# Four-layer transformer stack on one core: row turning moved later in three softmax layers, the far bias of the fourth layer's maxima computed on VectorE

### Which function is being tuned?

```python
energy = einsum('bhqd,bhkd->bhqk', q, k)
rel = clip(pos[:, None] - pos[None, :] + (N - 1), 0, bias_table.shape[0] - 1)
energy = energy + bias_table[rel].transpose(2, 0, 1)[None]
att = softmax(energy / (sqrt(C) * temp), axis=-1)
out = einsum('bhqk,bhkd->bhqd', att, v) ...@ Wp + bp
scores0 = x[:, 0, :] @ Wr + br; idx = top_k(scores0, 2)      # two experts per batch
h = gelu(einsum('bsd,bkde->bkse', x, W1[idx]) + b1[idx])     # then W2, mean of the two
```

### What does the change do?

It has three parts. (1) In all softmax layers the turning, copying and sending of the maxima's rows stands 1.2 steps later in the list, and turning and dividing of attended heads one step later. (2) The DMA issuer sends the expansion of a batch behind a row DMA of the batch before: in the two causal layers the second half waits until three rows have landed, in the fourth layer both halves until two have. (3) In the fourth layer the three far bias matmuls of the maxima go. VectorE takes the maximum of the plain blocks, and for the first two query blocks a second instruction (`tensor_tensor_reduce`) adds the turned bias, `L.tilt`, to the far blocks and takes their maximum; the turned bias is made once per launch by 32 transposes and eight copies. That layer's preparation of a batch stands 6 steps sooner, its ring of probabilities has 8 places where it had 16, and the two expert activations stand side by side, the second expert's in the other ring's bank.

```diff
--- before.py
+++ after.py
@@ -23,6 +23,7 @@
 KROWS = NPART * NPART * HD
 KMAX = P - NPART
 TABLE_PARTS = 8
+LOWEST = float(np.finfo(np.float32).min)
 LN_EPS = 1e-05
 E0, F0, TOP0 = 16, 512, 4
 E1, F1 = 8, 512
@@ -250,6 +251,7 @@
             L.MX, L.ST = mx_banks, st_banks
             L.PR = p_ring
             L.copies = copies
+            L.behind_row = {0: 2} if biased else {1: 3}
             L.sorted, L.routed = None, []
             used[0] = 0
             L.w = {k: carve([P, D]) for k in ("q", "k", "v", "o")}
@@ -483,6 +485,9 @@
             q_rows = L.qd.rearrange("d i (o h) t -> o (d i) h t", o=1)
             for half in range(HALVES):
                 heads = slice(half * H // HALVES, (half + 1) * H // HALVES)
+                if not first and half in L.behind_row:
+                    settle(sp)
+                    sp.wait_ge(L.nmrow.sem, L.nmrow.at(whole(b.index - 1), 16 * L.behind_row[half]))
                 sp.dma_start(copy_of(L.Kx, b)[0:KROWS, heads, :], k_rows[:, :, heads, :].rearrange(
                     "r o h t -> r o (h t)").to_broadcast([NPART * HD, NPART, H * T // HALVES])).then_inc(L.kx[half].sem, 16)
                 sp.dma_start(copy_of(L.Qx, b)[0:KROWS, heads, :], q_rows[:, :, heads, :].rearrange(
@@ -508,18 +513,9 @@
             pe.wait_ge(L.mx_free.sem, L.mx_free.at(START, n + 1 - len(L.MX)))
             for k, j in enumerate(heads):
                 h = g * HG + j
-                far = L.biased and q < 2
                 ins = pe.matmul(mx[:, k * w:(k + 1) * w], Qx[0:KMAX, h, q * P:(q + 1) * P],
-                                Kx[0:KMAX, h, 0:w], start=(k == 0 or not L.causal), stop=not (L.causal or far),
+                                Kx[0:KMAX, h, 0:w], start=(k == 0 or not L.causal), stop=not L.causal,
                                 skip_group_check=L.causal)
-                if far and q == 0:
-                    pe.matmul(mx[:, 2 * P:3 * P], L.bias[:, h, P:2 * P], ident[:],
-                              start=False, stop=False)
-                    ins = pe.matmul(mx[:, 3 * P:4 * P], L.bias[:, h, 0:P], ident[:],
-                                    start=False, stop=True)
-                if far and q == 1:
-                    ins = pe.matmul(mx[:, 3 * P:4 * P], L.bias[:, h, P:2 * P], ident[:],
-                                    start=False, stop=True)
             if L.causal:
                 n_heads = len(heads)
                 edge = mx[:, 0:n_heads * w].rearrange("p (j k) -> p j k", k=w)[:, :, q * P:(q + 1) * P]
@@ -533,14 +529,24 @@
             w = (q + 1) * P if L.causal else T
             mx = L.MX[n % len(L.MX)]
             dve.wait_ge(L.mx_full.sem, L.mx_full.at(START, n + 1))
-            dve.reduce_max(L.mx[:, g % 2, q, heads[0]:heads[-1] + 1],
-                           mx[:, 0:w * len(heads)].rearrange("p (j k) -> p j k", k=w),
-                           AX.X).then_inc(L.mx_free.sem, 1)
+            far = (2 - q) * P if L.biased and q < 2 else 0
+            ins = dve.reduce_max(L.mx[:, g % 2, q, heads[0]:heads[-1] + 1],
+                                 mx[:, 0:w * len(heads) - far].rearrange("p (j k) -> p j k", k=w - far), AX.X)
+            if far:
+                j = heads[0]
+                dve.wait_ge(L.mx_free.sem, L.mx_free.at(START, n))
+                settle(dve)
+                ins = dve.tensor_tensor_reduce(
+                    out=L.shifted[:, 0:far], in0=mx[:, w - far:w], in1=L.tilt[:, g * HG + j, 0:far], scale=1.0,
+                    scalar=LOWEST, op0=ALU.add, op1=ALU.max, accum_out=L.mx_far[:, g % 2, q, j:j + 1])
+            ins.then_inc(L.mx_free.sem, 1)
             if i < len(L.maxes) - 1:
                 return
 
             dve.wait_ge(L.mx_free.sem, L.mx_free.at(START, n + 1))
             m, nm = L.mx[:, g % 2], L.nm[:, g % 2]
+            if L.biased:
+                link(dve, L, dve.tensor_tensor(m[:, 0:2, :], m[:, 0:2, :], L.mx_far[:, g % 2], ALU.max))
             link(dve, L, dve.tensor_scalar(nm[:, :, 0, :], m, -1.0, None, ALU.mult))
             link(dve, L, dve.scalar_tensor_tensor(out=L.mr[:], in0=m, scalar=-1.0, in1=nm[:, :, 0, :],
                                                   op0=ALU.mult, op1=ALU.subtract))
@@ -765,11 +771,11 @@
                         done += len(sub)
                         steps.append((begin + done - 1 + LAG + 0.5, "attend", g, k, b))
                     end = begin + S - 1 + LAG
-                    steps += [(begin - LAST_MAX + 2.0, "max_rows", g, 0, b),
-                              (begin - LAST_MAX + 2.6, "copy_rows", g, 0, b),
-                              (begin - LAST_MAX + 2.9, "send_rows", g, 0, b),
-                              (end + 2.2, "attended", g, 0, b), (end + 4.6, "turn", g, 0, b),
-                              (end + 5.4, "divide", g, 0, b)]
+                    steps += [(begin - LAST_MAX + 3.2, "max_rows", g, 0, b),
+                              (begin - LAST_MAX + 3.8, "copy_rows", g, 0, b),
+                              (begin - LAST_MAX + 4.1, "send_rows", g, 0, b),
+                              (end + 2.2, "attended", g, 0, b), (end + 5.6, "turn", g, 0, b),
+                              (end + 6.4, "divide", g, 0, b)]
                 steps += [(n * NG * S + at, what, 0, i, b) for at, what, i in own(n)]
             L.steps_in_time = sorted(steps, key=lambda step: step[0])
             maxes = [(b.index, g, i) for _, what, g, i, b in L.steps_in_time if what == "max"]
@@ -1087,7 +1093,7 @@
                     (-38.0, "q", 0), (-37.3, "split_q", 0), (-36.0, "v", 0), (-35.2, "add_v", 0),
                     (-34.0, "logit", 0), (-33.2, "gate0", 0), (-32.2, "gate_exp", 0), (-31.5, "gate1", 0),
                     (-29.6, "gate2", 0), (-25.6, "rank", 0), (-24.7, "slots", 0), (-23.0, "gates", 0),
-                    (47.2, "turn_att", 0), (47.9, "copy_att", 0), (49.2, "out", 0), (50.0, "add_out", 0)]
+                    (48.2, "turn_att", 0), (48.9, "copy_att", 0), (50.2, "out", 0), (51.0, "add_out", 0)]
             lay_out(L, own)
             END = whole(NBATCH - 1)
 
@@ -1900,10 +1906,10 @@
                     (-38.0, "q", 0), (-37.3, "split_q", 0), (-36.0, "v", 0), (-35.2, "add_v", 0),
                     (-34.0, "hidden", 0), (-33.3, "relu", 0), (-32.4, "hidden", 1), (-31.7, "relu", 1)] + [
                     step for e in range(E2) for step in (
-                        (-30.0 + 1.6 * e, "rebuild", e), (-29.4 + 1.6 * e, "differ", e), (-28.5 + 1.6 * e, "square", e))] + [
-                    (-15.5, "loss", 0), (-14.6, "choose", 0),
-                    (37.0, "a", 0), (37.7, "copy_a", 0),
-                    (47.2, "turn_att", 0), (47.9, "copy_att", 0), (49.2, "out", 0), (50.2, "add_out", 0)]
+                        (-31.0 + 1.6 * e, "rebuild", e), (-30.3 + 1.6 * e, "differ", e), (-29.4 + 1.6 * e, "square", e))] + [
+                    (-15.2, "loss", 0), (-14.4, "choose", 0),
+                    (39.0, "a", 0), (39.7, "copy_a", 0),
+                    (48.2, "turn_att", 0), (48.9, "copy_att", 0), (50.4, "out", 0), (51.4, "add_out", 0)]
             lay_out(L, own)
 
             def sp_prog(sp):
@@ -2076,12 +2082,15 @@
 
 
         def layer3():
-            L = attention_plan(3, False, ["xnT", "k", "q", "v", "merit"],
-                               ["pt0", "pt1", "h0", "h1", "pt2", "pt3", "mix", "aT", "out"],
-                               [bank[3], bank[4], bank[7]], [bank[5], bank[6]], 16, None, True, copies=NHALF)
+            L = attention_plan(3, False, ["xnT", "k", "q", "v", "merit", "h1"],
+                               ["pt0", "pt1", "h0", "pt2", "pt3", "mix", "aT", "out"],
+                               [bank[3], bank[4], bank[7]], [bank[5], bank[6]], 8, None, True, copies=NHALF)
             s = lambda name, k, before=0: Signal(sem(f"{name}3"), k, before)
             L.scale = carve([P, 1])
             L.bias = carve([P, H, HANKEL])
+            L.tilt = carve([P, H, HANKEL])
+            L.shifted = carve([P, HANKEL])
+            L.mx_far = carve([P, 2, 2, HG])
 
             L.hankel = L.probs[:, 0:H * HANKEL // T, :].rearrange("p a (c i) -> p (a c) i", i=HANKEL)
             L.table = carve([H, 384])
@@ -2108,15 +2117,15 @@
 
 
             def own(n):
-                start = [(-54.0, "loaded", 0), (-30.0, "bias", 0)] if n == 0 else []
+                start = [(-59.5, "loaded", 0), (-30.0, "bias", 0)] if n == 0 else []
                 return start + [
-                    (-60.0, "center", 0), (-57.0, "scale", 0), (-55.0, "norm", 0), (-54.3, "copy_norm", 0),
-                    (-53.0, "k", 0), (-52.2, "split_k", 0), (-50.4, "split_k_rest", 0),
-                    (-51.0, "q", 0), (-50.3, "split_q", 0), (-48.5, "v", 0), (-47.7, "add_v", 0),
-                    (-46.5, "choice", 0), (-45.7, "choose", 0),
-                    (39.0, "hidden", 0), (39.7, "gelu", 0), (43.8, "hidden", 1), (44.5, "gelu", 1),
```

(21 more changed lines are left out.)

### Where does the old version spend its time?

The page is one execution under the profiler, slowest core; times in us unless marked ns, Lnnn a source line. Parts: engine busy times, 40 slices in busy tenths (PEclk is TensorE's granted clock), DMA queues, the critical chain, the costliest instruction groups (busy, mean ns, idle before and its releaser), DMA issues. The chain is left out here.

```text
span 2963.2 us, 46471 instructions
## 1 busy us (share of the span) xinstructions
PE 2524.5 (85%) x16466; PEld 1580.4 (53%) x16466; DVE 1544.2 (52%) x3816; ACT 1329.3 (45%) x2462; POOL 590.1 (20%) x594
## 2 busy tenths in 40 slices
PE   3688888799994899999995788888877999999997
PEld 2344444488884466666894344444444555555553
DVE  6466666511112356555534566666645666666652
ACT  0344444444443432333131355555542666665665
POOL 3433223100002654552002211111001000000000
PEclk9798999999997799999997799999988999999999
DMA  3212222167774100000362211111112111111011
GB/s 111 72 58 64 74 71 71 60 194 206 213 210 136 29 25 20 25 26 8 102 192 84 74 44 52 53 54 55 45 37 60 39 44 49 49 49 39 29 37 30
DMA packets 132374, 214.13 MB, mean 72 GB/s; under 512 B 22664, under 2 KB 91824, under 8 KB 125232
## 3 DMA queue, kind: packets, MB, share of 16 engines
q1 hardware_dynamic: 119024, 186.88, 21.7%
q0 software_dynamic: 10240, 20.99, 2.4%
q10 hardware_dynamic: 2880, 3.28, 0.4%
HBM read 158.50 MB, written 51.40 MB: 71 GB/s over the span
## 5 line engine op out<-in xcount | busy, mean ns | idle before, releaser
L536 DVE TENSOR_REDUCE arena<-bank 128x1 f32<-128x512 f32 (+3 forms) x1216 | 778.1, 658 | 582.9 <-PE bank L526 273.6
L602 ACT ACTIVATE arena<-bank 128x512 f32<-128x512 f32 x640 | 373.7, 598 | 452.4 <-PE bank L592 369.9
L580 PE MATMUL bank<-arena 128*128 128x512 bf16 (+3 forms) x1536 | 448.1, 334 | 88.2 <-ACT arena L602 52.9
L512 PE MATMUL bank<-arena 125*128 125x512 bf16 (+3 forms) x1536 | 467.5, 340 | 33.3 <-DMA arena<-q_parts 25.7
L602 ACT ACTIVATE arena<-bank,arena 128x512 f32<-128x512 f32 x512 | 337.5, 688 | 235.2 <-PE bank L580 85.9
L617 PE MATMUL bank<-arena 128*32 128x512 f32 (+3 forms) x3072 | 330.1, 517 | 0.9 <-ACT arena L602 0.8
L580 PEld LDWEIGHTS bank<-arena 128*128 128x128 bf16 x1536 | 137.9, 100 | 320.2 <-ACT arena L602 178.9
L935 POOL DMA_INDIRECT back_rows<-sorted_out,back_now x160 | 154.6, 966 | 502.0 <-issue 226.9
L512 PEld LDWEIGHTS bank<-arena 125*128 125x128 bf16 x1536 | 142.0, 101 | 158.2 <-DVE arena L536 62.9
L1173 ACT ACTIVATE arena<-bank,arena 128x256 f32<-128x256 f32 x320 | 131.9, 471 | 162.0 <-PE bank L1223 162.0
L1019 PE MATMUL bank<-arena 128*128 128x128 f32 x1664 | 202.5, 275 | 0.2 <-ACT arena L1173 0.2
(11 more groups left out here) (250 smaller groups left out, 3771.5 us busy)
## 6 DMA issues: line engine op xcount, KB each, us to landing
arena<-k_parts SPq DMA_DIRECT2D x48, 576.0 KB
arena<-q_parts SPq DMA_DIRECT2D x48, 576.0 KB
arena<-in_L_ffn_w SPq DMA_DIRECT2D x80, 320.0 KB, 3.6
arena<-in_L_ffn_w SPq DMA_DIRECT2D x80, 258.0 KB, 3.0
arena<-sorted_in SPq DMA_DIRECT2D x104, 128.0 KB, 2.6
sorted_out<-arena SPq DMA_DIRECT2D x104, 128.0 KB, 3.5
arena<-in_L_ffn_w SPq DMA_DIRECT2D x24, 512.0 KB, 3.8
k_parts<-arena SPq DMA_DIRECT2D x24, 384.0 KB
```

Of the source, the lines that this page charges most:

```text
L512: ins = pe.matmul(mx[:, k * w:(k + 1) * w], Qx[0:KMAX, h, q * P:(q + 1) * P], Kx[0:KMAX, h, 0:w], start=(k == 0 or not L.causal), stop=not ...
L536: dve.reduce_max(L.mx[:, g % 2, q, heads[0]:heads[-1] + 1], mx[:, 0:w * len(heads)].rearrange("p (j k) -> p j k", k=w), AX.X).then_inc(L.m ...
L580: ins = pe.matmul(st[:, c:c + w], Kx[:, h, kb * P:(kb + 1) * P], Qx[:, h, T - w:T], start=(c == 0), stop=not (L.causal or far), skip_group ...
L602: act.activation(L.probs[:, n % L.PR, 0:w], st[:, 0:w], ACT.Exp, scale=L.scale).then_inc(L.st_free.sem, 1)
```

### What were the times without the change?

| what | value |
|---|---|
| profiled execution, own time | 2965.01 us |
| its span | 2963.2 us |
| PE / DVE / ACT / POOL busy | 85% / 52% / 45% / 20% |
| fourth layer, 2300 to 2400 us: PE, DVE, ACT busy | 94.11, 62.15, 62.32 us of 100 |
| its granted TensorE clock there | 1.00 |
| first layer, 300 to 400 us: PE, DVE, ACT busy; clock | 83.34, 63.42, 44.91 us; 0.90 |
| third layer, 1800 to 1900 us: PE, DVE, ACT busy; clock | 87.51, 63.80, 50.12 us; 0.95 |
| one batch of the fourth layer (row of the chain to the same row, 2438.89 to 2525.32) | 86.4 us |

### What happened to the run time?

Run time went down by 2.5%.

The kernel after takes 2890.14 us (median of nine runs, 2882.87 to 2903.26) where the kernel before takes 2966.49 (ten runs). The ratio is 0.9746, with a 95% interval of 0.9722 to 0.9769: 2.5% faster, about 76 us. The prediction was 2903 us.

A forecast was written before the change was run, and what follows sets the result against it. The prediction took TensorE to set the fourth layer's pace, busy 94.11 of 100 us. From 2973 us it subtracted 56 for the fourth layer and 14 for the causal layers, giving 2903 us, range 2870 to 2940.

The forecast's parts named there:

- Causal layers: Causal layers: turning 1.2 steps later removes much of TensorE's 14.8 and 29.3 us waits, part returns before scores; 14 us gained.
- Fourth layer: Fourth layer: far bias matmuls removed from TensorE, 10.6 us per batch, 84 us in eight; less 28 for waits and clock, 56.
- VectorE's room: Fourth layer: VectorE gets 8 us more per batch, about 62 of 76; room on average, less in each group's first-half maxima.
- ScalarE's exponentials: Fourth layer: ScalarE's two-bank loop of 688 ns exponentials shows more often; shares the 28 us given back.
- the clock: Fourth layer: TensorE's clock may sag when it pauses; shares the 28 us given back.
- The extra setup: Setup falls into the 11.7 us in which TensorE waits for the first expansion, and costs nothing.
- the start of the sum: Whole kernel: time before the change, taken as 2973 us, from which the gains of 56 and 14 us are subtracted.

### Why was the prediction right in its total and wrong in its parts?

The kernel went from 2966.49 to 2890.14 us, inside the forecast of 2903 us (2870 to 2940). Two causes carry most of it, and each was tried alone against the kernel before (2967.87 us beside these runs). Placing the turning of the maxima's rows 1.2 steps later, alone, took 2937.4 us: 30 us, with -26 in the first layer, -14 in the third and +11 in the fourth by the profiled executions. Adding the far bias of the maxima on VectorE instead of TensorE, alone, took 2937.9 us: 30 us, all in the fourth layer (-32 there). Together these are 60 of the 76 us. The other 16 came with the rest of the change. Turning and dividing the attended heads a step later in the causal layers, added to the later rows, took 2929.2 us, 39 us less than before; the remainder was not taken apart. In the whole change the profiled executions show -43.9 us in the first layer's attention, -1.0 in the third, -40.4 in the fourth.

- **Causal layers, forecast -14 us, profile -45.** The mechanism was right: TensorE stood before the turning matmul until VectorE had the row parts. The size was wrong, and in both steps of the argument. The forecast read 14.8 us from 340 us of the first layer; over its whole attention those waits were 36.1 us (29.5 for VectorE and 6.6 beside), and they fell to 2.7. And it said that a later row returns part of that as a wait before the scores. In the first layer that wait stayed as it was (41.3 and 20.9 us before, 39.3 and 22.9 after); 12 us came back, but in small waits at other places, so that TensorE's idle time fell by 21.2 us. On top came what was not counted at all: the clock was 0.93 instead of 0.89, and the same matmuls took 22.8 us less. In the third layer the give-back before the scores did happen: the row wait of 34.9 us fell to 1.9, and waits for the row DMA grew from 4.9 to 15.6. Waits of the reconstruction matmuls for VectorE grew too, from 13.4 to 20.4 us; they are 15.5 with the rows alone, and the whole change also moves those steps. Still TensorE's idle time fell by 13.5 us there, and its busy time took the gain back: the same matmuls took 12.6 us more, at a clock of 0.90 instead of 0.93. Why the clock fell in this layer and rose in the first is open. With the rows alone moved the layer was 14 us shorter, with the turned heads beside them 6.
- **Fourth layer, forecast -56 us, profile -40.** The forecast took 10.6 us per batch off TensorE and gave a third back. A full batch went from 86.3 to 81.9 us, so 6.3 were given back: this term of the sum was too large. By the profile, TensorE's busy time fell by 8.3 us per batch, 2.3 less than the work removed, while its clock fell from 1.00 to 0.97; and its idle time rose by 4.0 us, from 5.4 to 9.4. The waits that grew most in six batches are the one for the row DMA (3.6 to 17.9 us), a new one of the turning of the rows behind VectorE's output addition (0 to 9.7) and the one for the exponential (5.0 to 11.2). The lower clock does not explain the batch either: with the bias alone moved it was 0.99, and the batch took the same 82.0 us. Those six batches gave 26 us of the 40; the way from the layer's first choice of experts to the first expert matmul became 4 us shorter (89.1 to 84.9), and the last stretch, from the seventh batch's expert matmul to the end, 10 us (128.3 to 118.1).
- **VectorE's room, the first of the three reasons forecast for the give-back** (the others were ScalarE's exponentials and the clock). This reason was wrong, and its cost was put too high. The forecast added 0.26 us per pair, 8 us per batch. The pair's three records do add up to 0.92 us (422, 414 and 83 ns), 0.23 more than the 0.69 of the single reduction, but they overlap: from the first start to the last end are 0.76 us, and VectorE's busy time rose by 3.5 us per batch (325.5 to 346.8 in six). With the bias left out of VectorE's work altogether the batch took 82.1 us, the same. Sending the rows of three of the four groups 1.2 steps sooner in this layer took the DMA wait from 17.9 to 11.2 us and gave nothing either (batch 81.9). So neither VectorE nor the late row alone holds the batch at 82. The weight loads of the scores wait longer for the exponentials (73.3 us in six batches before, 108.3 with the bias alone, 117.0 after), which fits a loop of score, exponential and attend through two banks, at 0.69 us an exponential. No kernel changed that loop alone, so this is argued, not shown.
- **The rest of the fourth layer.** The later rows alone lengthened a batch to 88.1 us, yet the whole change is no slower per batch than the bias alone (81.95 and 82.01 us). So something in it paid the 1.8 us of the rows back: the lead of six steps, the expert activations side by side (ScalarE's busy time fell from 326.9 to 310.4 us in six batches), or that the later row costs nothing once TensorE has idle time. No kernel told these apart.
- **The extra setup (turning the bias once, eight more rounds of transposes and copies), forecast as free.** VectorE copies the last of the eight more rounds by 2197.4 us, and TensorE's first maxima matmul starts at 2203.5, when the first expansion has landed (14.28 us of the chain, from 2189.0). They cost nothing, as said.
- **Holding the expansions behind a row** was given no time in the forecast. Without it the kernel after took 2879.5 us: no gain is to be seen from it.

The two wrong sizes, -14 for -45 and -56 for -40, went opposite ways. That the total came out 13 us from the measured one is luck; half of these 13 us is the start of the sum, 2973 us, where the median of all ten runs is 2966.5.

### What carries over to other kernels?

In a fixed list of steps, where an engine that is 80% busy waits for a small result of another engine, it is worth trying to place the step that takes the result a step later. Count such waits over the whole stage, and place by place: the same three numbers gave 26 us where the wait existed and cost 11 us in a layer that had none. Work taken off an engine that was 94% busy gave less than half of its time here; try the part alone, because the wait that a row names may be only the last of several that end together. And look at busy time and clock beside the waits: in the third layer's profiles 13.5 us less idle time stood against 12.6 us more for the same matmuls.

### What did the runs show of the hardware?

The accumulating VectorE operation is two records. Groups by form of the kernel after, six batches of the fourth layer (busy us, mean ns, idle before):

```profile
L533 DVE TENSOR_REDUCE arena<-bank 128x1 f32<-128x256 f32 x96 | 40.5, 422 | 33.5 <-PE bank L516 30.9
L539 DVE CUSTOM_DVE_ANT_0 arena<-bank,arena 128x256 f32<-128x256 f32 x96 | 39.7, 414 | 0.0
L539 DVE CUSTOM_DVE_ANT_0 arena<-bank,arena 128x128 f32<-128x128 f32 x96 | 26.9, 280 | 0.1
L539 DVE DVE_READ_ACCUMULATOR2_ANT arena<- 128x1 f32 x192 | 15.9, 83 | 0.0
```

The addition and maximum over 256 columns cost 414 ns and the read of its result 83 ns, and the reduction of the other 256 columns 422 ns. In the timeline they overlap:

```profile
2374.28 0.42 DVE L533 TENSOR_REDUCE arena<-bank 128x1 f32<-128x256 f32 x1
2374.62 0.41 DVE L539 CUSTOM_DVE_ANT_0 arena<-bank,arena 128x256 f32<-128x256 f32 x1
2374.96 0.08 DVE L539 DVE_READ_ACCUMULATOR2_ANT arena<- 128x1 f32 x1
```

From the reduction to the end of the read are 0.76 us, where one reduction over 512 columns took 0.69. The Trainium skill says, in "VectorE: DVE Perf Modes", section "Two Vector instructions with no wait between them", that an operation with an accumulator output is two instructions, the main one and a read of the accumulator; the trace agrees, with 83 ns for the read.

The mean granted clock of a stretch did not simply follow the share of TensorE's idle time. In the first layer's attention it did: idle time went from 21% to 19% of the stretch, the clock from 0.89 to 0.93, and this doubled what the shorter idle time was worth (21.2 us less idle, 22.8 us less busy). In the third layer the idle share also fell, from 16% to 13%, but the clock went from 0.93 to 0.90. In the fourth layer's six batches the whole change had 9.4 us of idle time per batch and a clock of 0.97; the bias alone had about as much (10.9 us, or some 9 when 47 missing records count 0.22 us each) and a clock of 0.99. Its longest named waits are shorter, 2.5 us against 3.4 for the row DMA, but no run varies that alone. These clocks are means over the two levels, 1.2 and 2.4 GHz. One kernel's code can also give two means: the third layer shows 0.93 in the kernel before and 0.91 in the one with the bias alone, whose third layer is the same.
